# Softmax attention: two VectorE operations ahead of the scores' maximum, ScalarE's payload rows behind the exponentials

**Profiler page.** One profiled execution on the slowest core, in us unless ns is written; L12 is line 12 of the kernel. 1 busy time (PEld: TensorE's weight loads), 2 busy tenths in 40 slices (PEclk: granted clock), 3 DMA queues, 4 the chain that ended last, 5 costly groups with the idle time before them and its releaser, 6 DMA issues.

```text
span 615.2 us, 18556 instructions
## 1 busy us (share of the span) xinstructions
PE 577.1 (94%) x5660; PEld 502.4 (82%) x5660; DVE 451.5 (73%) x2195; ACT 419.2 (68%) x1066; POOL 364.2 (59%) x524
## 2 busy tenths in 40 slices
PE   8999999996999979999998999999989998999993
PEld 5889999973788759999995878888768876899992
DVE  2676778965788977999973555555568887898994
ACT  3577787988889647788854355445488964777881
POOL 4456668999066674788862222232205777477886
PEclk8999999998999988999999999999999999999998
DMA  5872000113144472433214000000014445233320
GB/s 138 243 275 72 2 10 18 36 36 113 43 124 143 142 245 71 122 102 94 74 47 116 11 27 19 19 19 27 28 39 124 142 135 162 65 97 90 97 78 25
DMA packets 59486, 53.36 MB, mean 87 GB/s; under 512 B 9372, under 2 KB 53829, under 8 KB 59069
## 3 DMA queue, kind: packets, MB, share of 16 engines
q1 hardware_dynamic: 52442, 35.67, 21.1%
q0 software_dynamic: 5568, 12.96, 6.2%
q10 hardware_dynamic: 1378, 3.55, 1.5%
HBM read 30.81 MB, written 19.83 MB: 82 GB/s over the span
## 4 chain that ended last, share of the span: by engine, by line
PE 63%; DVE 11%; POOL 9%; issue 8%; ACT 3%; DMA 3%; DVEq 1%; ACTq 1%; POOLq 0%; SPq 0%
POOL x_dram L1552 5%; PE wide L1798 5%; PE bank L1782 5%; PE wide L1767 5%; PE wide L653 4%; PE bank L1604 4%; PE wide L1276 2%; PE bank L1247 2%; PE wide L697 2%; PE bank L706 2%; PE wide L1277 2%; POOL rstd L1545 2%; PE wide L1615 2%; PE wide L670 2%; PE wide L1303 2%
## 5 line engine op out<-in xcount | busy, mean ns | idle before, releaser
L1604 PE MATMUL bank<-zt,late 128*128 128x128 f32 x624 | 86.5, 281 | 2.7 <-DVE room_f L1673 2.6
L1505 POOL DMA_INDIRECT sorted_dram<-rows_e,pos x64 | 64.1, 1001 | 32.2 <-issue 31.3
L1604 PEld LDWEIGHTS bank<-zt,late 128*128 128x128 f32 x624 | 78.5, 196 | 4.5 <-DVE room_f L1673 4.1
L1748 POOL TENSOR_TENSOR rstd<-var_m,half_neg 128x4 f32<-128x4 f32 (+1 forms) x20 | 17.7, 887 | 93.7 <-DVE var_m L1892 93.7
L1545 POOL TENSOR_TENSOR rstd<-var_e,half_neg 128x1 f32<-128x1 f32 x78 | 53.9, 691 | 19.1 <-DVE var_e L1682 17.0
L1615 PE MATMUL wide<-late,room_f 128*128 128x128 f32 x416 | 55.1, 275 | 0.0
L1630 ACT ACTIVATE late<-we 128x512 f32 x80 | 50.4, 631 | 6.2 <-issue 2.3
L1615 PEld LDWEIGHTS wide<-late,room_f 128*128 128x128 f32 x416 | 50.6, 192 | 0.4 <-issue 0.4
L1552 POOL DMA_INDIRECT out<-xout,dest x39 | 40.2, 1031 | 12.4 <-issue 11.9
L1498 POOL TENSOR_TENSOR rstd<-var_m,half_neg 128x2 f32<-128x2 f32 x32 | 23.0, 719 | 39.3 <-DVE var_m L1395 38.3
L1552 POOL DMA_INDIRECT x_dram<-xout,dest x39 | 40.1, 1029 | 9.0 <-issue 9.0
(11 more groups left out here) (332 smaller groups left out, 1781.7 us busy)
## 6 DMA issues: line engine op xcount, KB each, us to landing
rows_e<-sorted_dram SPq DMA_DIRECT2D x78, 128.5 KB, 2.1
we<-L_ffn_W SPq DMA_DIRECT2D x16, 256.0 KB
early<-late SPq DMA_DIRECT2D x128, 32.0 KB
rows_e<-y_dram SPq DMA_DIRECT2D x32, 128.0 KB
sorted_dram<-L_attn_a_x ACTq DMA_DIRECT2D x2, 1028.0 KB
y_dram<-grams SPq DMA_DIRECT2D x16, 128.0 KB, 1.8
y_dram<-att_t SPq DMA_DIRECT2D x16, 128.0 KB, 1.8
xa<-x_dram SPq DMA_DIRECT2D x3, 640.0 KB, 6.4
```

The source lines that it names most:

```text
L1505: nc.gpsimd.indirect_dma_start(sorted_dram[n][:, :], bass.IndirectOffsetOnAxis(ap=pos[:, p % 3, t:t + 1], axis=0), pay[:, p % PAYS, t, :], ...
L1604: last = nc.tensor.matmul(to[:, (m % 2) * P:(m % 2 + 1) * P], we_t[:, c1, m * P:(m + 1) * P], zt[:, c1, 0, 0:P], start=True, stop=True)
```

**Timings so far.**

| what | us |
|---|---|
| median of 3 runs (lowest, highest) | 618.63 (617.87, 619.53) |
| the profiled execution's own time | 616.96 |
| its span | 615.2 |
| TensorE busy in the span | 577.1 (94%) |
| VectorE busy | 451.5 (73%) |
| ScalarE busy | 419.2 (68%) |
| stretch 180 to 190 us (first softmax attention): TensorE, VectorE, ScalarE busy | 9.93, 8.34, 8.92 |
| stretch 485 to 495 us (second one): TensorE, VectorE, ScalarE busy | 10.00, 8.58, 9.41 |

**Reference program.**

```python
def _L0_ffn_ref(x, Wqkv, bqkv, Wo, bo, g1, be1, g2, be2, Wg, W1, b1, W2, b2):
    ...
    y = _layer_norm(x + _mha(x, Wqkv, bqkv, Wo, bo), g1, be1)
    z = _layer_norm(y + _moe(y, Wg, W1, b1, W2, b2), g2, be2)
    return z
...
x = x + _L0_ffn_ref(_layernorm(x, axis=-1), ...)
x = x + _L0_attn_b_ref(_layernorm(x, axis=-1), ...)
x = x + _L0_ffn_ref(_layernorm(x, axis=-1), ...)
```

**Patch.** Two moves inside the passes of the softmax attention; no operation is added, removed or resized. ScalarE's payload rows (with their wait for `shift`) go from the end of the pass to a place between `Exp` and `q_x`. VectorE's second `bn_stats` and the multiplication of `seen` by `weight` go ahead of the wait for the scores and their maximum.

```diff
                         act.wait_ge(g["centred"], o + p + 1)
                         nc.scalar.activation(s16[:, p % 3, :, :], s16[:, p % 3, :, :], ACT.Exp).then_inc(g["exp"], 1)
+                    if has(7):
+                        p = i - 7
+                        c, c3 = p % PAYS, p % 3
+                        act.wait_ge(g["shift"], o + p + 1)
+                        if p >= PAYS:
+                            act.wait_ge(sorted_[c], uses(p, PAYS, 32) - 32)
+                        for t in range(2):
+                            last = nc.scalar.activation(pay[:, c, t, 0:D], tmp[:, c3, t, :], ACT.Identity,
+                                                        bias=shift[:, c3, t:t + 1], scale=rstd[:, c3, t:t + 1])
+                        last.then_inc(g["z1"], 1)
                     if has(2):
                         p, c = i - 2, (i - 2) % 3
                         act.wait_ge(g["qq"], o + p + 1)
...
                         last.then_inc(g["k"], 1)
-                    if has(7):
...
-                        last.then_inc(g["z1"], 1)
                     hat_copies(act, *hats_between(n, i - 1))
...
+                    if has(11):
+                        p = i - 11
+                        nc.vector.bn_stats(stats[:, p % 3, 1, :], tmp[:, p % 3, 1, :]).then_inc(g["norm"], 1)
+                    if has(12):
+                        dve.wait_ge(g["seen"], 2 * (o + r) + 1)
+                        nc.vector.tensor_tensor(seen[:, :, :], seen[:, :, :], weight, ALU.mult).then_inc(g["seen"], 1)
                     if has(7):
                         p, c = i - 7, (i - 7) % 3
                         dve.wait_ge(g["s"], o + p + 1)
                         nc.vector.tensor_reduce(out=mx[:, c, :], in_=scores(p), axis=AX.X, op=ALU.max).then_inc(g["max"], 1)
-                    if has(12):
-                        dve.wait_ge(g["seen"], 2 * (o + r) + 1)
-                        nc.vector.tensor_tensor(seen[:, :, :], seen[:, :, :], weight, ALU.mult).then_inc(g["seen"], 1)
-                    if has(11):
-                        p = i - 11
-                        nc.vector.bn_stats(stats[:, p % 3, 1, :], tmp[:, p % 3, 1, :]).then_inc(g["norm"], 1)
```

**Forecast.** The prediction took a new loop through shift, payload rows, q_x, scores and maximum to bound the full passes; 11.4 us there plus 3.7 us at the end, 15 us in each of two attentions, gave 648 us, 8 in 10 between 636 and 658.

**Effect.** New time over old: 1.0573, so slower.

The kernel became slower: 655.0 us median of 6 runs (653.72 to 658.14) against 619.47 us of the kernel before on the same chip (617.87 to 624.74). The ratio of the two is 1.0573, with a 95% interval of 1.0536 to 1.0609. The profiled execution has a span of 651.9 us against 615.2 us, 36.7 us more. A ratio in this document leaves out disturbed executions; a median and its range do not, so the two can differ by a few tenths of a per cent.

The account below looks back on a forecast made before the run.

Parts of the forecast that it names:

- The new loop, and its passes: Softmax attention, passes 7 to 17: q_x waits for shift and payload, scores for q_x, maximum for scores, next shift for all.
- The length of a pass: Full softmax attention passes: the loop was summed to 5.02 us from one maximum to the next, 1.04 more than before.
- Payload rows and `q_x`: ScalarE's part of the loop in a full pass: 0.88 us for payload rows, then 0.83 us for q_x.
- The step from the scores' start to the maximum: Part of the loop in a full pass, taken as 0.79 us.
- The chain from the maximum over `gone` to `shift`: VectorE's part of the loop: 0.92 us to the end of gone, then 1.50 us to the end of shift.
- The full passes together: 11 passes of each softmax attention, where payload rows and q_x share a pass: 11.4 us more per attention.
- The passes at the end: Last 4 passes of each attention: rows_w copy behind the payload feeds the next statistics, about 0.9 us each, 3.7 us.
- that lower clock: A lower TensorE clock in the new gaps could add some time; no size was given.
- VectorE's half worth little: Two operations go into VectorE's 0.33 us wait for the scores; maximum to end of gone goes from 1.13 to 0.92 us.
- VectorE's chain from the scores to `gone`: Full passes before the change: with TensorE nearly full, this chain closes the loop of 3.98 us a pass.
- Nothing behind the stage hides it: After the softmax attention: its passes release the experts, so the added time is not hidden.
- The sum: 11.4 us in full passes plus 3.7 us at the end, together 15 us in each of two attentions, 30 in all.

**Why the prediction was right, and where its sum was off.**

The main cause of the slowdown is a new loop through two engines. ScalarE works its list in order, and the change put the payload rows, which need VectorE's `shift` of the same pass, ahead of `q_x` and `rows_w`, which VectorE needs before it can make the next `shift`. ScalarE stood idle 59.0 us for `shift` in all 32 pairs (5.3 us in 3 pairs before), and a pass went from 3.98 to 5.16 us. With the payload rows at the same new place but one pass later, so that their `shift` was already there, the kernel took 616.95 us (0.9933 of the kernel before, 0.9904 to 0.9963); with the payload rows moved and VectorE as before it took 654.14 us.

On this order the Trainium skill, "Perfetto Trace Analysis", section "Tensor Engine Instruction (MATMUL, LD_WEIGHTS)", says that ScalarE's and VectorE's queues are strictly first in, first out. The trace agrees: `q_x` started at 189.05 us although the product that it copies had ended at 186.32 us, because the payload rows ahead of it waited for `shift` until 188.27 us.

Point by point:

- **The new loop, and its passes.** The prediction said that payload rows, `q_x`, scores, maximum and `shift` would wait for each other in the 11 passes that hold both payload rows and `q_x`. That was right: eleven passes are slow in each attention, from 4.84 to 5.51 us, most of them 5.16 us.
- **The length of a pass: 5.02 us predicted, 5.16 us measured** (one pass of the first attention, 185.86 to 191.02 us). Two terms were mis-sized and partly cancel. Payload rows and `q_x` were counted as 0.88 and 0.83 us one behind the other; they overlap by 0.10 us and took 1.59 us together, from 188.27 to 189.86. The step from the scores' start to the maximum was counted as 0.79 us, which it was before, and took 1.10 us (189.92 to 191.02), because the way that ended last was not the one over the scores. It ran over `rows_w`, the copy that ScalarE makes behind `q_x`, the first statistics, and the two operations that the change put ahead of the maximum. For the full passes the prediction had left this way out. By the scores alone the maximum could have come at 190.71 us, and the pass would have been 4.85 us, an estimate. With the payload rows behind `q_x`, so that only the way over `rows_w` was left, the pass was still 4.42 us and the kernel took 638.75 us.
- **The chain from the maximum over `gone` to `shift`.** Predicted 0.92 and 1.50 us; measured 0.90 and 1.47 us (185.86 to the end of `gone` at 186.76, and from there to the end of `shift` at 188.23). Right.
- **The full passes together: 11.4 us an attention predicted.** It was 13.8 and 14.0 us. The longer pass is 11 x 0.14 = 1.5 us of it. Another 11 x 0.07 = 0.8 us is that the prediction took 3.98 us as the pass before, from one pair of maxima, where the mean over the eleven was 43.0 / 11 = 3.91 us.
- **The passes at the end: 0.9 us in each of 4 passes, 3.7 us an attention, predicted,** because the `rows_w` copy would stand behind the payload rows and feed the next statistics. The mechanism held and the size did not. In the second attention, at a granted clock of 1.00, such a pass had these rows before,

```profile
510.97 0.15 DVE L1431 SCALAR_TENSOR_TENSOR shift<-mvs,rstd 128x2 f32<-128x2 f32 x1
...
511.54 0.29 DVE L1446 BATCH_NORM_STATS2 stats<-rows_w 128x6 f32<-128x128 f32 x1
...
514.32 0.18 DVE L1429 TENSOR_TENSOR logit<-rows_w,rstd 128x16 f32<-128x16 f32 x1 [0.34 <-POOL rstd L1498]
514.41 0.15 DVE L1431 SCALAR_TENSOR_TENSOR shift<-mvs,rstd 128x2 f32<-128x2 f32 x1
```

  and these after:

```profile
546.85 0.15 DVE L1431 SCALAR_TENSOR_TENSOR shift<-mvs,rstd 128x2 f32<-128x2 f32 x1
...
548.23 0.29 DVE L1446 BATCH_NORM_STATS2 stats<-rows_w 128x6 f32<-128x128 f32 x1 [0.89 <-ACT rows_w L1361]
...
550.82 0.15 DVE L1431 SCALAR_TENSOR_TENSOR shift<-mvs,rstd 128x2 f32<-128x2 f32 x1
```

  The first statistics start 1.38 us after `shift`, where it was 0.57 us, and the trace names `rows_w` as what they waited for. But from there to the next `shift` it took 2.59 us instead of 2.87 us, as `logit`, just ahead of `shift`, no longer waited 0.34 us for GpSimd's `rstd`. So this pass became 0.53 us longer (3.44 to 3.97 us), and the last four together 2.1 us (13.78 to 15.84 us between their `shift`s), about 0.5 us each and not 0.9. Between the last maximum and the count of the rows the added time was 4.5 us in the first attention and 1.8 us in the second. In the first one the granted clock was 0.85 from 220 to 245 us, and the output projection's first product (L1276) took 0.80 us there for two matmuls (at 234.20 us), against 0.48 us in the full passes. Some of the first attention's extra comes from that lower clock, as the prediction allowed; how much was not measured apart. That the two ends together came near the predicted 7.4 us is luck: too large a term for the passes, and a lower clock in one attention that the sum did not hold.
- **VectorE's half worth little.** Right: alone it gave 617.22 us, 0.9979 of the kernel before (0.9952 to 1.0007), which is not clear of 1. The prediction also held that VectorE's chain from the scores to `gone` set the pace before. That is borne out only in part: alone, this half took 0.24 us from that chain in a pass (1.13 to 0.89 us), and the mean full pass became 0.05 and 0.11 us shorter in the two attentions (42.99 to 42.49 us and 43.21 to 41.97 us for eleven). TensorE had been busy 19.93 us of 20 there. Together with the payload rows' move it is worth nothing: with that move alone a pass was 5.11 us, with both 5.16 us, since the two moved operations now stand in the stretch between `rows_w` and the maximum.
- **Nothing behind the stage hides it.** Right: from the second attention's count to the end it took 95.0 us against 95.2 us, so the delay went through in full.

The sum was 30 us (22.8 in the full passes, 7.4 at the ends) and the measured medians differ by 35.5 us, the profiled spans by 36.7 us. Against the spans, the full passes were 5.0 us longer than summed (27.8 us), the ends 1.1 us shorter (6.3 us), and 2.7 us lie outside the two attentions, which the sum did not have: 0.9 us before the first mark, 2.0 us between the attentions and -0.2 us behind. What made the 2.0 us between the attentions was not tried and stays open. The granted clock may have a part in it, but that is not shown: from 347.2 to 367.2 us its mean was 0.93, and 1.00 at the like place of the kernel before (328 to 348 us).

The durations of ScalarE's rows can be estimated from the Trainium skill, "ScalarE: Activation LUTs", section "What ACT_TABLE_LOAD costs": 186 ns, plus 0.833 ns an element, plus about 93 ns for each per-partition operand, with neighbours overlapping by about 93 ns. For a payload row of 128 elements with two such operands that estimate is 479 ns, and two of them take 0.86 us. The trace agrees, with 487 ns for one and 0.88 us for two, and with the 0.10 us by which `q_x` started ahead of the payload rows' end.

**What to carry to other kernels.**

Before an instruction is moved ahead on an engine that works in order, write down from which pass its inputs come and which later instructions of that engine feed the maker of those inputs. If they are in the same pass, the move closes a loop, and the period becomes the sum round it, even where no engine is full: TensorE was busy 15.93 us of 20, VectorE 13.14 and ScalarE 13.30. The same move can be free if the moved step takes the item of one pass earlier: here the place was the same, and the kernel took 616.95 us instead of 655.0 us. When the period of such a loop is summed, follow every way from the stalled engine back to the start, as the longest of them counts.

**What the runs showed that was not expected.**

Two ways back from ScalarE to VectorE end almost together. With the payload rows' move alone, the scores started at 190.27 us in one pass, which plus 0.79 us gives 191.06 us for the maximum, and `rows_w` through the statistics gave 191.10 us, where the maximum started. With both moves the same sum gives 190.71 us for a maximum that started at 191.02 us. So, by these rows, shortening the way that ends last without the other would gain no more than their difference, 0.04 us or 0.31 us a pass. That was argued from the rows and not run.

With the payload rows at their new place but one pass later, the kernel was slightly faster than before (0.9933, 0.9904 to 0.9963), where the prediction had held ScalarE's half to be a pure loss. Most of this gain is VectorE's half, which that kernel holds as well. Alone it brought the median from 619.03 to 617.22 us, and both together to 616.95 us; the 22 full passes took 86.2 us before, 84.5 us with VectorE's half and 84.0 us with both. That the payload rows' place adds anything is not shown, as the intervals of the two ratios overlap (0.9952 to 1.0007 for VectorE's half).

A fifth of idle time did not cost TensorE its clock in the full passes: from 180 to 200 us it was busy 15.93 us of 20 and had a mean granted clock of 1.00, the 2.4 GHz level. Between 220 and 245 us, at the end of the first attention, the mean was 0.85, so part of that stretch was at 1.2 GHz, with 18.54 us of 25 busy; from 525 to 550 us, at the end of the second, it was 1.00 with 19.84 us of 25 busy. In the kernel before, 205 to 228 us had 0.98 with 17.70 us of 23 busy.
